# Pacing GpSimd's indirect transfers by a signal that their descriptors are written

## The edit

```diff
+QUEUE = 2
...
+        s_gen = sem("s_gen")
...
+            issued = itertools.count()
+
+            def queue_free():
+                n = next(issued)
+                if n >= QUEUE:
+                    pool.wait_ge(s_gen, n - QUEUE + 1)
+
...
                         pool.wait_ge(l_src[(e - FLIGHT) % RS * TPC + r], 16 * ((e - FLIGHT) // RS + 1))
+                    queue_free()
                     nc.gpsimd.indirect_dma_start(
+                        engine_sem=s_gen,
                         out=g_src[:, e % RS, row(r)], out_offset=None, in_=rows,
...
+                    queue_free()
                     nc.gpsimd.indirect_dma_start(
+                        engine_sem=s_gen,
                         out=g_dst[:, c % RD, row(r)], out_offset=None, in_=x,
...
+                    queue_free()
                     nc.gpsimd.indirect_dma_start(
+                        engine_sem=s_gen,
                         out=rows, out_offset=bass.IndirectOffsetOnAxis(ap=end_i[:, t:t + 1], axis=0),
```

More of the change, by code:

```diff
@@ L3 @@
 from contextlib import ExitStack
+import itertools
 P = 128
```

## The computation

```python
def _egnn_conv(x, src, dst, edge_attr, W_msg, W_edge, W_root, b):
    msg = x[src] @ W_msg + edge_attr @ W_edge
    agg = jax.ops.segment_max(msg, dst, num_segments=x.shape[0])
    agg = jnp.where(jnp.isneginf(agg), 0.0, agg)
    return agg + x @ W_root + b
c1 = jax.nn.leaky_relu(_egnn_conv(X, src, dst, edge_attr, W1_msg, W1_edge, W1_root, b1))
c2 = jax.nn.leaky_relu(_egnn_conv(c1, src, dst, edge_attr, W2_msg, W2_edge, W2_root, b2))
return _layernorm(x + c2, axis=-1)
```

## Where the time went without the edit

| quantity | value |
|---|---|
| time, median of 3 runs | 1244.1 us (1243.52 to 1244.3) |
| time of the profiled execution | 1244.94 us |
| its span | 1243.1 us |
| GpSimd (POOL) busy | 934.0 us, 75%, 986 instructions |
| TensorE (PE) busy | 1031.0 us, 83% |
| VectorE (DVE) busy | 842.2 us, 68% |
| ScalarE (ACT) busy | 691.7 us, 56% |
| share of 16 DMA engines for software-made transfers | 15.4%, 48.23 MB |
| from issue to landing, source gathers, median | 4.3 us |
| from issue to landing, scatters, median | 3.0 us |

### Profiler output for the unedited kernel

How to read it: one execution, slowest core, us unless ns; L and a number is a source line. 1 busy time by engine, 2 the same in 40 slices (tenths; PEclk the granted TensorE clock), 3 DMA queues, 4 the chain that set the end, 5 groups by cost and what they waited for, 6 DMA issues and landing times.

```text
span 1243.1 us, 17632 instructions
## 1 busy us (share of the span) xinstructions
PE 1031.0 (83%) x4312; PEld 693.4 (56%) x4312; DVE 842.2 (68%) x1879; ACT 691.7 (56%) x1669; POOL 934.0 (75%) x986
## 2 busy tenths in 40 slices
PE   4788787787999999928989889898888988999950
PEld 2344444444666666616666666666666765666630
DVE  4454454557687887818777777777777778888750
ACT  2354454556566666615656565665656567666650
POOL 7777777777777777777777777777777777777775
PEclk9988877999555555559878887888978886555555
DMA  7877788789999767755555655555564635777620
GB/s 215 256 235 229 219 265 243 228 271 335 367 391 382 249 209 222 215 147 136 160 150 132 165 123 165 139 149 146 138 163 122 178 117 160 223 215 210 209 98 32
DMA packets 105949, 248.96 MB, mean 200 GB/s; under 512 B 26640, under 2 KB 27536, under 8 KB 105848
## 3 DMA queue, kind: packets, MB, share of 16 engines
q1 hardware_dynamic: 67432, 161.21, 42.5%
q0 software_dynamic: 31360, 48.23, 15.4%
q10 hardware_dynamic: 7056, 38.40, 8.2%
HBM read 141.94 MB, written 105.80 MB: 199 GB/s over the span
## 4 chain that ended last, share of the span: by engine, by line
PE 32%; DMA 17%; issue 15%; ACT 14%; POOL 10%; DVE 8%; POOLq 2%; ACTq 0%; DVEq 0%; SPq 0%
DMA agg_table<-nat,end_i 8%; DMA g_src<-in_x,src_i 8%; PE ps L448 7%; ACT yo L605 7%; PE ps_z L458 6%; POOL agg_table L283 5%; PE ps_m L438 5%; PE ps_n L505 3%; PE ps_n L506 3%; POOL g_src L261 3%; ACT nat L672 3%; PE ps_t L434 3%; ACT c1d L695 2%; PE ps_r L542 2%; PE ps_r L544 2%
## 5 line engine op out<-in xcount | busy, mean ns | idle before, releaser
L458 PEld LDWEIGHTS ps_z<-wr,c1t 97*128 97x128 f32 x1568 | 308.5, 275 | 165.1 <-issue 164.2
L448 PE MATMUL ps<-xtb,wr 97*96 97x512 f32 x392 | 301.9, 864 | 11.9 <-DMA xtb<-in_xt 7.3
L458 PE MATMUL ps_z<-wr,c1t 97*128 97x96 f32 x1568 | 297.3, 355 | 0.2 <-DVE yo L781 0.2
L605 ACT ACTIVATE yo<-yo,shift,rstd 128x96 f32<-128x96 f32 x638 | 238.0, 457 | 0.5 <-DVE shift L755 0.5
L283 POOL DMA_INDIRECT agg_table<-nat,end_i x196 | 187.9, 959 | 60.5 <-issue 49.1
L283 POOL DMA_INDIRECT out<-nat,end_i x196 | 187.9, 959 | 59.8 <-issue 36.3
L261 POOL DMA_INDIRECT g_src<-agg_table,src_i x196 | 186.4, 951 | 59.7 <-issue 56.1
L261 POOL DMA_INDIRECT g_src<-in_x,src_i x196 | 185.2, 945 | 61.0 <-issue 50.6
L272 POOL DMA_INDIRECT g_dst<-in_x,own_i x196 | 185.8, 948 | 59.7 <-issue 57.9
L739 DVE TENSOR_TENSOR_SCAN mx<-mask,mx,ps_m 96x512 f32<-96x512 f32 x96 | 122.1, 1272 | 89.8 <-PE ps_m L438 89.8
L774 DVE TENSOR_TENSOR c1t<-ps,c1t 96x512 f32<-96x512 f32 x196 | 134.4, 686 | 46.7 <-ACT c1t L579 42.5
(11 more groups left out here) (60 smaller groups left out, 1162.3 us busy)
## 6 DMA issues: line engine op xcount, KB each, us to landing
xtb<-in_xt SPq DMA_DIRECT2D x98, 384.0 KB, 5.8
xn<-in_x SPq DMA_DIRECT2D x97, 384.0 KB, 6.0
out<-yo SPq DMA_DIRECT2D x97, 384.0 KB, 5.6
agg_table<-zero ACTq DMA_DIRECT2D x48, 768.0 KB, 6.1
mask<-mask_row SPq DMA_DIRECT2D x98, 192.0 KB
root_keep<-rt SPq DMA_DIRECT2D x49, 192.0 KB, 4.1
rt<-root_keep SPq DMA_DIRECT2D x49, 192.0 KB, 2.4
xe<-in_eat SPq DMA_DIRECT2D x98, 64.0 KB, 3.5
```

Source lines behind the costliest of these rows:

```text
L448: nc.tensor.matmul(ps_1[0:D, h, :], wr1[:, :], xtb[:, k, half(h)], start=True, stop=True).then_inc(d_1, 1)
L458: last = nc.tensor.matmul(ps_z[:, h, row(j)], c1t[:, q % 2, cols(h * HJ + j)], wr2[:, :], start=True, stop=True)
L605: last = nc.scalar.activation(yo[:, q % YR, row(j)], yo[:, q % YR, row(j)], ACT.Identity, bias=shift[:, q % 2, j:j + 1], scale=rstd[:, q % ...
```

## On the chip

The kernel now needs 0.85% more time.

With the change the kernel takes 1253.94 us (median of 7 runs, 1253.57 to 1257.3) beside 1244.32 us for the kernel before (median of 8, 1243.52 to 1245.36). The ratio is 1.0085 with a 95% interval of 1.0073 to 1.0096: the change makes the kernel slower by 0.8%. The seven times lie in two groups, four of 1253.57 to 1253.94 us and three of 1256.34 to 1257.3 us; nothing on record says what separates them. The profiled execution took 1256.53 us, as the upper group, and its span is 1254.7 us, 11.6 us more than the span before.

The account below looks back on a forecast made before the run. The prediction took GpSimd's stream of 980 issues, about 0.95 us busy and 0.30 us idle each, as the bound. Wait 0 and signal 0 were added to 1244.1 us, forecast as 1244.5 us, range 1241 to 1268 us.

Parts of the forecast that it names:

- the likeliest case: Whole kernel: time within 0.2% of the kernel before, forecast at 1244.5 us, chance 0.51.
- what bounds the kernel: GpSimd's issue stream bounds it end to end: 933.2 us busy plus 300.7 us idle, of a 1243.1 us span.
- the wait costs 0: Added wait before an issue, naming the issue two back: already met or sheltered by the issue ahead; sum 0.
- what the 0.30 us at a chunk head proved: Scatter chunk head: unchanged 0.30 us idle means register load and waits run during the issue ahead, leaving 0.95 us for them.
- the signal: Added signal per issue, the uncertain term: costs nothing visible if part of the ordinary end of an instruction.
- The named way to the slower side: Signal lengthens each of 980 issues: 9.8 us per 10 ns, 1264 us at 20 ns; slower by over 0.2% had chance 0.40.
- The central sum: Whole kernel: 1244.1 us plus 0 for wait and signal, written as 1244.5 us.

## Looking back

### Why the prediction was half right

The measured 1253.94 us lies within the predicted 1241 to 1268 us, but the likeliest case, no change at 1244.5 us with a chance of 0.51, did not come; the kernel became slower by 9.6 us, for which 0.40 had been given.

**The main cause.** GpSimd's sequencer ran many issues ahead of the engine (10.9 us at the first chunk of the table scatter, 7.8 us as the median in the last scatter), and that lead hid its stalls: register loads of up to 1.8 us, and others of 0.8 to 2.6 us at eleven fixed transfers. Waiting for the transfer two back keeps the lead at about 2.2 us, which hides 0.76 us of such a stall (one issue of 1.25 us, less the 0.49 us by which the way through signal and sequencer is longer than the usual gap of 0.30 us). The rest comes out in 25 gaps worth 10.4 us in the traced execution, where the kernel before had two worth 0.8 us. With the same waits set eight back the kernel took 1244.91 us, ratio 1.0004, with one such gap; three back, 1.0014 of the kernel before; one back, 1753.95 us.

**Right: what bounds the kernel.** The prediction took GpSimd's stream of 980 issues, about 0.95 us busy and 0.30 us idle each, as the bound from end to end. With the wait one back each issue's idle rose by 0.49 us and the time by 510 us: nothing absorbs what an issue loses.

**Wrong: the wait costs 0.** This is the step that failed. It was said that the wait "is met before it is asked", and that a satisfied wait hides in the 0.95 us of the issue ahead. Both took the sequencer for a helper that works one issue ahead. But it asks when it gets there, and that was several issues early: by the register loads, 5.8 us or nearly five issues in the median of the table scatter and 10.9 us at its first chunk, when the transfer two back had not even begun. So the wait was not just one of the instructions of 17 to 43 ns that the trace shows for it; it was a brake on a stream that had been ahead. The times of the sequencer's own instructions in the kernel before would have told: the first register load at 272.0 us for a transfer at 282.9 us.

**Wrong: what the 0.30 us at a chunk head proved.** The prediction read from a gap of 0.30 us at the head of a scatter chunk that a register load and several waits fit into the 0.95 us of one issue. The row it read, at 341.82 us, is no head but the third transfer of its chunk. Most heads did have 0.30 us, but one, at 324.14 us, had 0.95 us behind a load of 1.76 us, longer than the 0.95 us of one issue. And the usual 0.30 us also follows when such loads are hidden in several issues, and that was so: 17 of the 49 loads of the table scatter took over 1 us. With the wait two back the gaps at twelve such heads were 0.34 to 0.75 us. A gap that doesn't move shows that the work is hidden, not by how much.

**Of the right size for a wrong reason: the signal.** The named way to the slower side was a signal that lengthens each issue, 9.8 us for every 10 ns; it was priced at 20 ns, for which there was no row. The loss was 9.6 us, inside the stated range only thanks to this term, but with the signals alone the kernel took 1244.52 us, ratio 1.0003 (0.9994 to 1.0013), its issues 959 and 945 ns long as before. The signal costs nothing that can be measured. The central sum, "1244.1 + 0 = 1244.5", also does not come out; it gives 1244.1 us, which changes nothing in the judgement.

**Left open.** Eleven of the 25 gaps, worth 7.0 us, come from stalls of the sequencer that are no register loads: with those loads left out the kernel took 1251.49 us and these gaps stood at the same transfers, from number 577 to 777 forty apart. What makes the sequencer stop there was not found. The issues of the profiled execution with the change were also 2.2 us longer in sum; no experiment was made for that. Nor was it tested what set the lead before. The kernel's own waits for landing bound it: a source gather waits for the transfer twelve back to have landed, and a scatter from its ninth transfer on for the one eight back. An estimate from the traces of the kernel before, with the medians of 4.3 and 3.0 us from issue to landing: at the load ahead of the next transfer the lead can be 13 x 1.25 - 4.3 = 12 us behind the gathers and 9 x 1.26 - 3.0 = 8.3 us in the scatters, beside the 10.9 us and the median of 7.8 us measured.

The Trainium skill bears on this in "TensorE: Matmul & The Clock Gate", in the table at its head: GpSimd's queue is 8 deep and strictly first in, first out. The trace of the kernel before shows a lead of more than eight: the first register load of the last scatter began at 976.0 us, for a transfer that started at 988.09 us, with nine transfers between the one that was running and that one, and for the third chunk (982.8 and 998.23 us) there were twelve. The measurement decides how far ahead the sequencer runs; with the change there was never more than one such transfer.

### What to carry to other kernels

Before a wait is added on an issuing engine, read from the trace when its sequencer executes its own instructions and how far that is ahead of the engine; a wait on recent work of the same engine can be unmet when asked and cuts the lead to that distance. The lead hid stalls that no busy row shows: here a wait eight back was free, three back cost 0.14%, two back 0.8% and one back 41%. Before a row is read as the head of a chunk, count the transfers up to it. A cost per item that gives the measured sum isn't its cause until it has been run alone.

### What the runs showed of the hardware

- The way from the end of one indirect transfer on GpSimd, through its signal and the sequencer, to the start of the next is about 0.79 us, read with a wait for the transfer just ahead; with the next one queued the gap is 0.30 us.
- A signal at the writing of the descriptors adds nothing to an indirect transfer of 128 rows: the means of the five groups are 945 to 959 ns with it and without it.
- The register load from SBUF by GpSimd's sequencer isn't of one length: here are those of the kernel before for the last scatter, with a median of 302 ns, where those for the table scatter had 625 ns and up to 1757 ns.

```profile
L314 POOLq TENSOR_LOAD <-pair_i x49: 294/302/802, 976.0 to 1222.1; - x49
```

- The Trainium skill, "DMA: Bandwidth & Descriptors", section "Latency and other measured facts", puts the floor of such a load at about 600 ns. The loads here went down to 294 ns, and the measurement decides.
- In this kernel the sequencer has stalls of 0.8 to 2.6 us at eleven fixed transfers, which are invisible as long as it is far enough ahead: with waits eight back none shows, three back two do, two back all eleven.
